# Target attention on eight cores: ScalarE casts a pair's high part before the relu of the next newer pair, and scores are taken one step later

## The diff under test

ScalarE's loop has the cast of pair t-3 ahead of the relu of pair t-2; before, it stood behind it. (The last four pairs are still cast in the step of their own relu, behind it.) TensorE takes the scores of a block of four pairs 7 steps after its last pair in place of 6, and VectorE reads a group's scores 8 steps after its last pair in place of 7, in the step in which it finds their maximum. In the last groups (the two ahead of those spread by TensorE, and those two) both stay where they were: `HURRIED_LAG` is looked up by the lag's value, so that `LAG_READ = 8` finds the 7 of `LAG_TOP`.

```diff
-LAG_SCORE = 6
+LAG_SCORE = 7
...
-LAG_READ = 7
+LAG_READ = 8
+LAG_READ_LATE = 7
...
+LAG_SCORE_HURRIED = 6
 HURRIED_LAG = {LAG_TOP: 7, LAG_SUMS: 8, LAG_PROBS: 8, LAG_POOL: 12}
...
+    SCORE_STEP = {p: p + (LAG_SCORE if GROUP_OF[p] < FIRST_HURRIED else LAG_SCORE_HURRIED)
+                  for p in range(QUADRANTS - 1, N_PAIRS, QUADRANTS)}
...
             for t in range(STEPS):
-                for pair in pairs_at(t, LAG_HIDDEN1):
-                    hidden_layer1(pair)
                 for pair in pairs_at(t, LAG_SPLIT1):
                     if pair < SPLIT_AT_ONCE and pair not in HIGH_STEP:
                         high1(pair)
+                for pair in pairs_at(t, LAG_HIDDEN1):
+                    hidden_layer1(pair)
...
-                for g in late_groups_at(t, LAG_READ):
+                for g in late_groups_at(t, LAG_READ_LATE):
                     read_scores(g)
                     find_top(g)
...
-                for pair in pairs_at(t, LAG_SCORE):
+                for pair in due(SCORE_STEP, t):
...
-                    if pair % QUADRANTS == QUADRANTS - 1:
-                        score(pair)
+                    score(pair)
```

## What the kernel has to compute

```python
att_in = jnp.concatenate([qe, keys, qe - keys, qe * keys], axis=-1)
h = jax.nn.relu(att_in @ W1 + b1)          # 256 wide
h = jax.nn.relu(h @ W2 + b2)               # 128 wide
scores = (h @ W3 + b3)[..., 0]
scores = jnp.where(mask_bool, scores, jnp.float32(-10000.0))
probs = jax.nn.softmax(scores, axis=-1) * mask_bool.astype(scores.dtype)
...
user_interest = jnp.einsum('bn,bnd->bd', probs, keys)
```

## The kernel as it stood

| what | value |
|---|---|
| median of 3 runs | 208.36 us |
| profiled execution's own time | 209.6 us |
| its span on the slowest core (core 7); the fastest core's | 207.8 us; 202.7 us |
| PE busy | 189.1 us (91%) |
| DVE busy | 182.6 us (88%) |
| ACT busy | 177.5 us (85%) |
| POOL busy | 14.3 us (7%) |
| ACT: relu of layer 1 (L423), 256 | 90.1 us, 464 ns each |
| ACT: cast of the high part (L432), 62 | 56.4 us, 912 ns each |
| ACT: relu of layer 2 (L438), 56 | 36.5 us, 652 ns each |
| DVE: low part (L537), 64 | 64.0 us, 999 ns each |
| PE: scores (L739), 128 matmuls | 14.1 us, 509 ns each |

### Profiler output for the unedited kernel

How to read it: one execution, slowest core, us unless ns; L and a number is a source line. 1 busy time by engine, 2 the same in 40 slices (tenths; PEclk the granted TensorE clock), 3 DMA queues, 4 the chain that set the end, 5 groups by cost and what they waited for, 6 DMA issues and landing times.

```text
span 207.8 us, 3743 instructions; the slowest of 8 cores (202.7 to 207.8 us)
## 1 busy us (share of the span) xinstructions
PE 189.1 (91%) x1078; PEld 168.5 (81%) x1078; DVE 182.6 (88%) x529; ACT 177.5 (85%) x462; POOL 14.3 (7%) x17
## 2 busy tenths in 40 slices
PE   6499989999999899999999999989999798988673
PEld 6489969897989779897989798979988696975431
DVE  0487999977669998999999998999899979999996
ACT  2069958799998799899989999899979899997681
POOL 1000000000000000000000000000021004001950
PEclk9799999999999999999999999999999999999999
DMA  5899999992082006500560019000840470008300
GB/s 127 181 281 310 339 337 334 326 330 115 8 197 115 5 2 128 191 3 1 69 255 0 2 14 289 22 0 2 162 161 0 45 273 4 2 2 203 126 0 4
DMA packets 7892, 25.80 MB, mean 124 GB/s; under 512 B 1480, under 2 KB 2240, under 8 KB 7872
## 3 DMA queue, kind: packets, MB, share of 16 engines
q1 hardware_dynamic: 7728, 25.36, 41.6%
q10 hardware_dynamic: 144, 0.20, 0.6%
HBM read 25.40 MB, written 0.16 MB: 123 GB/s over the span
## 4 chain that ended last, share of the span: by engine, by line
PE 42%; DVE 28%; DMA 10%; issue 9%; ACT 8%; SPq 1%; DVEq 0%; ACTq 0%
PE layer_ps L703 22%; PE layer_ps L721 16%; DVE hidden_low L537 7%; DVE user_weights L520 6%; DMA spread<-probs_dram 5%; ACT hidden L423 4%; PE score_ps L739 4%; DMA first_sb<-first 3%; DVE spread L622 3%; ACT hidden_high L432 3%; DVE kept_exps L584 2%; DVE layer_ps L622 2%; DVE probs L608 2%; DVE masked_scores L569 1%; DMA probs_dram<-probs 1%
## 5 line engine op out<-in xcount | busy, mean ns | idle before, releaser
L423 ACT ACTIVATE hidden<-layer_ps,biases 128x200 f32<-128x200 f32 x256 | 90.1, 464 | 10.7 <-PE layer_ps L703 10.4
L703 PE MATMUL layer_ps<-keys,user_weights 128*128 128x200 f32 x512 | 98.9, 337 | 0.3 <-ACT hidden L423 0.3
L703 PEld LDWEIGHTS layer_ps<-keys,user_weights 128*128 128x128 f32 x512 | 88.1, 191 | 9.7 <-issue 9.7
L537 DVE TENSOR_TENSOR hidden_low<-hidden,hidden_high 128x800 fp32r<-128x800 f32 x64 | 64.0, 999 | 8.6 <-ACT hidden_high L432 8.5
L432 ACT CAST hidden_high<-hidden 128x800 fp32r<-128x800 f32 x62 | 56.4, 912 | 0.1
L721 PE MATMUL layer_ps<-hidden_high,w_high 128*128 128x400 f32 x128 | 52.9, 413 | 3.1 <-DVE hidden_low L537 3.0
L520 DVE SCALAR_TENSOR_TENSOR user_weights<-first_sb,key_weights 128x256 f32<-128x256 f32 x128 | 55.3, 473 | 0.4 <-PE layer_ps L703 0.4
L721 PE MATMUL layer_ps<-hidden_low,w_high 128*128 128x400 f32 x128 | 44.2, 345 | 0.0
L721 PE MATMUL layer_ps<-hidden_high,w_low 128*128 128x400 f32 x128 | 44.1, 344 | 0.0
L438 ACT ACTIVATE hidden<-layer_ps,second_sb 128x400 f32<-128x400 f32 x56 | 36.5, 652 | 1.6 <-PE layer_ps L721 1.6
L622 DVE SCALAR_TENSOR_TENSOR spread<-keys,spread 128x200 f32<-128x200 f32 x88 | 29.2, 368 | 4.6 <-DMA spread<-probs_dram 4.6
(11 more groups left out here) (45 smaller groups left out, 76.2 us busy)
## 6 DMA issues: line engine op xcount, KB each, us to landing
keys<-keys_t SPq DMA_DIRECT2D x15, 800.0 KB, 19.1
spread<-probs_dram SPq DMA_DIRECT2D x28, 400.0 KB, 6.3
keys<-keys_t SPq DMA_DIRECT2D x3, 200.0 KB, 8.6
first_sb<-first SPq DMA_DIRECT2D x1, 576.0 KB, 7.1
mask_int<-mask SPq DMA_DIRECT2D x28, 3.1 KB
probs_dram<-probs SPq DMA_DIRECT2D x28, 3.1 KB
keys<-keys_t ACTq DMA_DIRECT2D x1, 200.0 KB, 7.3
second_sb<-second SPq DMA_DIRECT2D x1, 129.5 KB, 7.8
```

The lines of the kernel that those rows point to most:

```text
L423: last = nc.scalar.activation(hidden1[:, b, h, users(s)], layer1_ps[:, ps, h, users(s)], ACT.Relu, bias=biases[:, h, user:user + 1])
L537: nc.vector.tensor_tensor(hidden1_low[:, b], hidden1[:, pair % HIDDEN1_BUFS], hidden1_high[:, b].bitcast(F32), ALU.subtract).then_inc(low1 ...
L703: last = nc.tensor.matmul(layer1_ps[:, ps, h, users(s)], user_weights[:, b, s, h * P:(h + 1) * P], keys[:, pair, users(s)], start=True, st ...
```

## Forecast, written ahead of the run

Three engines were taken as almost equally loaded where the change acts, with TensorE's own waits setting the gain: 1.5 plus 2.0 less 0.5, 3.0 us net. 208.4 - 3.0 = 205.4 us, 8 times in 10 between 203.4 and 208.0.

## Measured

New time over old: 0.9738, so faster.

The kernel took 203.37 us (median of 4 runs, 202.96 to 204.12) against 208.69 us of the kernel before beside it (4 runs, 208.29 to 209.55): a ratio of 0.9738, with a 95% interval of 0.9702 to 0.9773, or 5.3 us less. The spans of the eight cores lay between 202.7 and 207.8 us before and lie between 198.1 and 201.5 us after. The profiled execution itself took 203.27 us, its span on the slowest core (core 1) 201.5 us. The granted clock was the same: 0.99 as the median of either die in both kernels.

What follows compares the result with a forecast made beforehand.

Steps and rivals of the forecast that it cites:

- The stretch from 40 to 60 us: TensorE is busy 19.76 of 20 us there, so nothing on ScalarE can shorten it by more than 0.24 us.
- A cast ahead of the relu fills ScalarE's idle time, and most of VectorE's 8.5 us goes: ScalarE idles 10.4 us for layer 1; cast first, the cast comes up to 1.4 us sooner, cutting VectorE's 8.5 us wait.
- 2.0 us from the waits ahead of the scores: Of TensorE's 3.0 us of "issue", read as waits for a second relu behind exponentials, scores one step later win 2.0.
- 1.5 us from the waits for the low part: Of TensorE's 3.0 us, 1.5 is won; the waits mostly go in the middle and stay for the last pairs.
- 0.5 us given back for reading the scores and finding their maximum back to back: A loss of 0.5 us set against the gains, for reading scores and finding the maximum back to back.
- The way to the other side: Relu behind the 0.87 us cast frees layer-1 PSUM later; 7 exponential groups lose 6.1 us: 211.5 us; slower given 0.10.

## Looking back

### Why the prediction was wrong

The direction and the gain from an earlier cast were forecast; the size was not, and neither was what removes the waits ahead of the scores. 3.0 us were forecast and 5.3 us came, and 203.37 us lies just below the forecast range of 203.4 to 208.0 us. The prediction added its gain up from three terms: 2.0 us from TensorE's waits ahead of the scores, 1.5 us from its waits for the low part, and 0.5 us given back. Measured from start to start on TensorE (how much later a set of scores or layer 2 starts behind the work ahead of it than where nothing waits; pairs 4 to 60, mean over the eight cores) the three were 3.0 us, 1.9 us and nothing that shows. The step that failed most is the first term.

**The main cause of the outcome is the order of ScalarE's step.** With that order alone, and the scores taken and read as early as before, the kernel took 203.74 us, a ratio of 0.9757 (0.9690 to 0.9824) against 0.9738 for the whole change. With the scores moved alone it took 207.74 us, 0.9969 (0.9928 to 1.0010). With ScalarE's work in the same ring but the cast of a pair one older it took 219.21 us. In the old order a cast stood behind the relu of the next newer pair, and ahead of the second relu. In the new one it follows its own pair's relu with only the second relu (and, once a group, the exponentials) between, so that VectorE has the high part sooner: with the order alone its wait for it, between 20 and 180 us on one core, falls from 9.2 to 2.5 us. And the second relu no longer has the cast between itself and a relu that waits for layer 1, so that the scores find it done: with the order alone TensorE lost 0.1 us ahead of the scores in pairs 4 to 60, against 3.4 us before.

**The stretch from 40 to 60 us.** The prediction said that nothing on ScalarE can shorten it by more than the 0.24 us that TensorE is idle there. This was right for that stretch, which did end at 20.00 of 20 us busy. As a guide to the middle of the kernel it misled: such idle time comes back with every group of eight pairs, 0.3 to 0.7 us each time in a mean over the cores. Four pairs take TensorE 10.80 us where nothing waits. The 44 pairs from pair 4 to pair 48 took 11.49 + 110.07 us, so that TensorE lost 11.49 + 110.07 - 11 x 10.80 = 2.8 us in them, and 2.6 of these came back.

**A cast ahead of the relu fills ScalarE's idle time, and most of VectorE's 8.5 us goes.** This step of the prediction held: 8.5 us fell to 2.8 us in the slowest cores' traces, and ScalarE's wait for layer 1 fell from 10.4 to 7.1 us.

**2.0 us from the waits ahead of the scores.** This term was too small, 2.0 us against 3.0. It began from the 3.0 us of "issue" and left out two rows of the same wait on the same core under other names, 0.7 us ended by VectorE's second relu and 0.5 us ended by ScalarE's: 4.2 us in all, of which the traces after show 0.3 to 0.9 us left in a core between 20 and 180 us. The reading of "issue" as a wait for a second relu was right (in one timeline that relu ended 0.10 us ahead of the scores), but what stood directly ahead of that relu was the cast; the exponentials, which the prediction named, had ended over 2 us before. The remedy named for it, a score taken one step later, was not what brought the gain. Alone it cut the loss ahead of the scores in pairs 4 to 48 from 2.7 to 0.5 us, but the loss ahead of layer 2 grew from 0.1 to 1.5 us, because the low part still came late (VectorE still waited 7.1 us for the cast on one core). The order alone takes the loss ahead of the scores there to 0.0 us with the scores at their old step, and adding the later step to the order brings nothing that the runs can tell.

**1.5 us from the waits for the low part.** This was too small as well, 1.5 us against 1.9, and it was taken as half of the 3.0 us in the idle rows of the matmuls, which show too little. In pairs 4 to 60 (mean over the cores) those rows have 1.4 us, the rows of the weight loads ahead of the same matmuls 2.1 us, and from start to start TensorE lost 2.2 us. The Trainium skill ("Perfetto Trace Analysis", section "Tensor Engine Instruction (MATMUL, LD_WEIGHTS)") says that a matmul's end in the profile is estimated, not observed. The 1.4 us against 2.2 us agree with taking matmul idle rows as a lower bound. Nearly all of the loss (2.1 us) lay in pairs 48 to 60, where the scores kept their old step, so that this gain is the order's.

**0.5 us given back for reading the scores and finding their maximum back to back.** Nothing of it shows: with the change four pairs take 10.80 us in every stretch from pair 4 to pair 44. From pair 44 to pair 60 the change took 0.3 us longer than the order alone.

**The way to the other side (a later relu holds the layer-1 buffer, 6.1 us lost)** did not come about: over the whole span of the slowest core TensorE's layer 1 waited 0.2 us for a relu, against 0.3 us before. ScalarE's relu still waits for layer 1 (7.1 us), so the cast ahead of it takes the place of idle time.

What stays open is how the gain divides between the two things that the order does at once, an earlier cast and a second relu just behind the relu. Two kernels point to a split. With the second relu ahead of a late cast, no wait of the scores for ScalarE was left in one core's rows, but TensorE lost 13.6 us ahead of layer 2. With an early cast and the second relu behind it, TensorE lost 0.25 us ahead of layer 2 but 5.4 us ahead of the scores. This suggests that the second relu's place brought the 3.0 us ahead of the scores, and the earlier cast the 1.9 us ahead of layer 2. It is not shown: the first of these kernels was slowed by the low part, which left the second relu more time, and the second by ScalarE itself.

### What to carry to other kernels

Where three engines hand work round in program order and all are some 90% busy or more (18.4 to 19.2 of 20 us in one stretch here), look for an instruction whose input is long ready but that stands behind one that still waits, and move it ahead; what stands behind the waiting instruction may gain as well. Then test the order apart from any change of lag that comes with it, since here the order was worth all of the 2.6% and the lag nothing that could be told. Add up every row of one wait, whatever name ended it, and size a gain by the distance from start to start against a stretch without a wait (10.80 us here), not by the idle rows of the matmuls alone. When a moved stage removes one wait, look for the wait behind it: the later scores alone won 2.3 us ahead of the scores in the middle of the kernel and lost 1.4 us of it ahead of layer 2. How many pairs behind its producer a stage runs can count more than anything else in the order: a cast of a pair one older cost 15 us here (219.21 against 203.74 us).

### What the runs showed of the hardware

A ScalarE instruction that waits by a semaphore for what the one ahead of it wrote does not overlap with it. In the kernel that casts each pair right behind its own relu, the cast began 0.03 us after that relu's end every time on all eight cores (as it does in the last pairs of the kernel before, cast the same way), while the second relu began 0.09 us ahead of that cast's end (70.12 + 0.86 - 70.89) and the next relu 0.09 us ahead of the second relu's end. The Trainium skill ("ScalarE: Activation LUTs", section "What ACT_TABLE_LOAD costs") says that back-to-back ACTIVATEs overlap by about 93 ns; these rows agree with 0.09 us for independent ones. One such dependent pair makes a step of relu, cast and second relu without a wait 2.66 us long from start to start, against 2.48 us in the other kernels (medians): 0.18 us a step. That was enough to make ScalarE the slowest engine: with the exponentials it needed 22.3 us for eight pairs, against TensorE's 21.6 us.

An instruction's own duration in the profile is not fixed by its work. From before to after, on the cores of the two pages, the mean of the relu rose from 464 to 509 ns and that of the cast from 912 to 956 ns, although the work is the same and ScalarE's busy time in all stayed at 177.5 to 177.6 us: the overlaps grew along with the durations. A step without a wait took 2.48 us from start to start in both kernels.
